# The last of 32 node tiles: its remainder products move to the other PSUM bank, its sum starts beside them, VectorE normalises it

## The chip, the cores and the metric

The kernel runs on one core of a Trainium2 chip. The metric is the device time of one execution in microseconds (us). Besides DMA, five engines take part: TensorE (PE, and PEld for its weight loads), VectorE (DVE), ScalarE (ACT), GpSimd (POOL) and SyncE (SP), which issues most DMAs. They run side by side, each its own list of instructions in order, and wait for one another only through semaphores.

## The reference, cut to what matters

```
N, D = 4096, 256                       # x: N x D, adj: N x N, both float32
head = (adj > 0)
head = head / max(sqrt(sum(head * head, axis=-1)), 1e-12)
inc  = adj + head
edge = (inc @ x) / sum(inc, axis=-1)   # a row's degree divides its row
y    = x + edge
out  = (y - mean(y)) / sqrt(var(y) + 1e-5)     # over the 256 columns of a row
```

Each row of `out` depends on one whole row of `adj` and on all of `x`.

## The kernel before, in words

The 4096 rows are worked off as 32 tiles of 128 rows; tile t uses slot s = t % 2 of every double buffer. A tile of `adj` comes in four pieces, called quarters. For each quarter ACT counts signs and scales the input (`sign_quarter`, `scale_quarter`), DVE forms `inc` and transposes it (`inc_quarter`, `transpose_quarter`), and the transposed matrix is split for TensorE into a rounded high part (ACT rounds quarters 0, 2 and 3, POOL quarter 1, `round_quarter`) and the remainder (POOL, `low_quarter`, 2.27 us each).

TensorE multiplies a tile in three steps (`tile`): two native products (`native_products`), then `split_products`. There 30 chunks of the high part meet `x_split`, which holds x's high part and its remainder side by side, so that `edge[s][:, 0:256]` collects high times high and `edge[s][:, 256:512]` high times remainder (line 1124, 512 columns at a time). Then 30 chunks of the remainder meet x's high part, 256 columns each (line 1133), and are added into `edge[s][:, 256:512]`. `edge[0]` and `edge[1]` are one PSUM bank each. `hi_used` rises when the high products of a tile are done, `edge_ready` when its remainder products are.

After that a tile's tail runs. DVE has the degree of each row from `sums` and its inverse `rdeg`; `y_first` (line 719) computes y = edge[256:512] * rdeg + x, `y_second` (line 724) adds edge[0:256] * rdeg. `statistics`, `mean_variance` and `variance_eps` (lines 729 to 738) give mean and variance. POOL raises variance + eps to the power -0.5: inside `norm_of` for most tiles, in `rstd_of` (line 500) for tiles 28 to 31. DVE forms shift = -mean * rstd (`shift_of`, line 747), ACT computes y * rstd + shift (`normalise`, line 266), SP stores the tile (`store`, line 173).

There is no scheduler. The order of each engine's list is the order in which the code is written. Tiles 10 to 27 run in hardware loops on ACT, DVE and POOL (on TensorE and SP up to tile 29, with SP behind by some tiles); the last tiles are written out, and the change lies there. SP's list at the end is: store 27, load x rows of tile 29, store 28, load 30, store 29, load 31, store 30, store 31, then a wait until all stores have landed. A load of x rows into the one buffer `xres` waits until the y of the tile before is done (`y_ready`).

Of the kernel before, what the change touches and what calls it, by code (L numbers as in the profile page):

```python
# [5 lines left out]
def gnn_resnorm_kernel(nc: bass.Bass, x: bass.AP, adj: bass.AP, out: bass.AP):  # L6
# [3 lines left out]
    ALU = mybir.AluOpType  # L10
# [28 lines left out]
    with ctx:  # L39
# [6 lines left out]
        def sem(name):  # L46
            return ctx.enter_context(nc.semaphore(name))
# [70 lines left out]
        edge_ready = sem("edge_ready")  # L118
        dve_step = sem("dve_step")
        y_ready = sem("y_ready")  # L120
        var_ready = sem("var_ready")
        rstd_ready = sem("rstd_ready")
        shift_ready = sem("shift_ready")
# [32 lines left out]
        @block.sync  # L156
        def _(sp):
            def load_quarter(t, s, k, reuse):
                if reuse:

                    sp.wait_ge(inc_ready, G * t - 2 * G + k + 1)
                for g in PORT_ORDER:
                    load_piece(sp, t, s, k, g)

            def load_residual(t, s, reuse):
                if reuse:

                    sp.wait_ge(y_ready, t)
                sp.dma_start(xres, x_rows[t]).then_inc(xres_in[s], 16)

            def store(t, s):
                sp.wait_ge(result_ready, t + 1)
                sp.dma_start(out_rows[t], y[:, s, :]).then_inc(stored[s], 16)

            def load_x(c):
                for g in PORT_ORDER:
                    sp.dma_start(x_stage[SQ * g:SQ * (g + 1), X_AT[c]:X_AT[c + 1], :].rearrange("p (b l) d -> p b (l d)", l=2),
                                 x_v[g, :, X_AT[c] // 2:X_AT[c + 1] // 2, :]).then_inc(x_in[c], 16)

            def load_x_native():  # L180
                for g in PORT_ORDER:
                    sp.dma_start(x_native[SQ * g:SQ * (g + 1), :, :].rearrange("p (b l) d -> p b (l d)", l=2),
                                 x_v[g, :, SPLIT // 2:B // 2, :]).then_inc(x_native_in, 16)

            for k in range(G):
                for g in (0, 1):
                    load_piece(sp, 0, 0, k, g)
            load_x_native()
            for k in range(G):
                load_quarter(1, 1, k, False)  # L190
            load_x(0)
            load_x(1)
            load_x(2)
            load_x(3)
            for k in range(G):
                load_quarter(2, 0, k, True)
            load_residual(0, 0, False)
            for k in range(G):
                load_quarter(3, 1, k, True)
            for t in range(4, 6):  # L200
                for k in range(G):
                    load_quarter(t, t % 2, k, True)
                if t == 5:
                    store(0, 0)
                load_residual(t - 3, 1 - t % 2, True)
            with sp.Fori(3, PAIRS) as u:
                for s in range(2):
                    t = 2 * u + s
                    for k in range(G):
                        load_quarter(t, s, k, True)  # L210
                    store(t - 5, 1 - s)
                    load_residual(t - 3, 1 - s, True)
            for t in range(TILES - 3, TILES):
                store(t - 2, t % 2)
                load_residual(t, t % 2, True)
            for t in range(TILES - 2, TILES):
                store(t, t % 2)
            for s in range(2):
                sp.wait_ge(stored[s], 16 * PAIRS)

        @block.scalar
        def _(act):
# [41 lines left out]
            def normalise(t, s):  # L264
                act.wait_ge(shift_ready, t + 1)
                nc.scalar.activation(y[:, s, :], y[:, s, :], ACT.Identity, scale=norm_rstd[:, s, G:G + 1],  # L266
                                     bias=shift[:, s:s + 1]).then_inc(result_ready, 1)
# [201 lines left out]
            round_quarter(31, 1, 3)  # L469
            normalise(29, 1)  # L470
            normalise(30, 0)
            normalise(31, 1)

        @block.gpsimd
        def _(pool):
# [22 lines left out]
            def rstd_of(t, s):  # L498
                pool.wait_ge(var_ready, t + 1)
                nc.gpsimd.tensor_tensor(norm_rstd[:, s, G:G + 1], count_var[:, s, G:G + 1], powers[:, G:G + 1],  # L500
                                        ALU.pow).then_inc(rstd_ready, 1)
# [17 lines left out]
            def round_quarter(t, s, q, own=True, reuse=True, staged=False):  # L519

                if staged:

                    pool.wait_ge(edge_ready, t - 1)
                    pool.wait_ge(x_lo_by_dve, X_PIECES)
                elif own and reuse:

                    pool.wait_ge(hi_used, t - 1 - FIRST_SPLIT)
                if own:
                    pool.wait_ge(incT_ready, G * t + q + 1)
                nc.gpsimd.tensor_scalar(hi_of(s, q), incT[:, s, 0:SPLIT, q, :], 1.0, 1.0,  # L530
                                        ALU.mult, ALU.mult).then_inc(hi_by_pool, 1)
# [94 lines left out]
            norm_of(31, 1)  # L626
            low_quarter(30, 0, 0)
            round_quarter(30, 0, 1)
            low_quarter(30, 0, 1)
            low_quarter(30, 0, 2)  # L630
            low_quarter(30, 0, 3)
            rstd_of(28, 0)
            low_quarter(31, 1, 0)
            round_quarter(31, 1, 1)
            low_quarter(31, 1, 1)
            low_quarter(31, 1, 2)
            low_quarter(31, 1, 3)
            rstd_of(29, 1)
            rstd_of(30, 0)
            rstd_of(31, 1)  # L640

# [1 line left out]
        def _(dve):  # L643
# [53 lines left out]
            def degree(t, s):  # L697
                dve.wait_ge(summed, t + 1)
                step(nc.vector.scalar_tensor_tensor(deg_pick[:, :], sums[s][:, 0:G], 1.0, own_quarter[:, :],
                                                    ALU.mult, ALU.mult, accum_out=deg[:, :]))  # L700
# [35 lines left out]
            def variance_eps(t, s):  # L736
                dve.wait_ge(dve_step, steps_to(t + 1))
                nc.vector.tensor_scalar(count_var[:, s, G:G + 1], mean_var[:, s, 1:2], EPS, None,
                                        ALU.add).then_inc(var_ready, 1)

            def shift_of(t, s, alone=0):

# [274 lines left out]
            variance_eps(29, 1)  # L1017
            transpose_quarter(31, 1, 3)
            shift_of(28, 0, alone=1)
            degree(30, 0)  # L1020
            inverse_degree(30, 0)
            y_first(30, 0, 15)
# [1 line left out]
            statistics(30, 0)  # L1024
            mean_variance(30, 0)
            variance_eps(30, 0)
            shift_of(29, 1, alone=2)
            degree(31, 1)
            inverse_degree(31, 1)
            y_first(31, 1, 15)  # L1030
            y_second(31, 1)
            statistics(31, 1)
            mean_variance(31, 1)
            variance_eps(31, 1)
            shift_of(30, 0, alone=3)
            shift_of(31, 1, alone=4)

        @block.tensor
        def _(pe):
# [68 lines left out]
                    last = native_matmul(s, SPLIT + n, x_native[:, n, :], n == 0, False)  # L1108
                last.then_inc(native_done, 1)

            def split_products(t, s, first, middle):

                t_split = t - FIRST_SPLIT
                pe.wait_ge(hi_by_act, len(ACT_HI) * (t_split + 1))
                pe.wait_ge(hi_by_pool, len(POOL_HI) * (t_split + 1))
                if first:

                    pe.wait_ge(x_lo_by_dve, X_PIECES)
                for b in range(SPLIT):
                    if ("hi", b) in middle:  # L1120
                        middle["hi", b]()

                    for c0, c1 in ((0, D), (D, 2 * D)) if b == 0 else ((0, 2 * D),):
                        last = nc.tensor.matmul(edge[s][:, c0:c1], inc_split[s][:, 0, b, :, :].rearrange("p q j -> p (q j)"),  # L1124
                                                x_split[:, b, :, :].rearrange("p h d -> p (h d)")[:, c0:c1],
                                                start=False, stop=False)
                last.then_inc(hi_used, 1)

                pe.wait_ge(lo_by_pool, G * t_split + G)
                for b in range(SPLIT):  # L1130
                    if ("lo", b) in middle:
                        middle["lo", b]()
                    last = nc.tensor.matmul(edge[s][:, D:2 * D], inc_split[s][:, 1, b, :, :].rearrange("p q j -> p (q j)"),  # L1133
                                            x_split[:, b, 0, :], start=False, stop=(b == SPLIT - 1))
                last.then_inc(edge_ready, 1)

            def tile(t, s, middle, first=False):

                native_products(t, s, middle)
                split_products(t, s, first, middle)  # L1140

            pe.wait_ge(consts_ready, 1)
            sum_early(0, 0)
# [48 lines left out]
                    tile(t, s, {SUMS_AT: lambda: sum_quadrants(t, s)})  # L1192
            for s in range(2):
                t = TILES - 2 + s
                tile(t, s, {SUMS_AT: lambda: sum_quadrants(t, s, signs=False)})


_INS = ["x", "adj"]
# [19 lines left out]
```

## Time and profile before

| | us |
|---|---|
| device time, median of 3 runs (lowest to highest) | 413.46 (413.26 to 413.9) |
| the profiled execution, its own time | 412.91 |
| its span, first to last instruction | 411.1 |
| time outside the span | 1.81 |
| TensorE busy | 390.0 (95%) |
| ACT, DVE, POOL busy | 373.6, 361.5, 343.7 |

The table's busy times are sums over the whole span. The granted TensorE clock is a mean 0.999 of full speed. A tile takes 11.55 us in the steady part. In the timelines below, the first column is the start in us from the span's start, the second the time from the first start to the last end of the merged instructions, the last number after x their count.

### The profile page before, as it was taken

Reading aid. Unit: us, or ns where it says so; the run is one execution under the profiler, and the core shown is the slowest. Engines: PE = TensorE matmul, PEld = TensorE weight load, DVE = VectorE, ACT = ScalarE, POOL = GpSimd, SP = SyncE. Lnnn points to the kernel's source line nnn. Section 1 sums busy time; section 2 is a strip of 40 time slices with the busy share of each in tenths; the row PEclk is TensorE's granted clock in tenths of the full one; section 3 lists DMA queues with packets and bytes.
Section 4 is the critical chain, followed back from the end, with each engine's and each line's share of the span. In section 5 each row is a group of like instructions: output and inputs, shape, how many; then the busy total and the mean of one; then the engine's idle time right before and its main releaser. Section 6 shows DMA issues by size and latency. Waiting matters only on the chain.

```text
span 411.1 us, 8801 instructions
## 1 busy us (share of the span) xinstructions
PE 390.0 (95%) x2216; PEld 342.5 (83%) x2216; DVE 361.5 (88%) x750; ACT 373.6 (91%) x512; POOL 343.7 (84%) x214
## 2 busy tenths in 40 slices
PE   0789999999999999999999999999999999999994
PEld 0778888788888888888888888888888888888884
DVE  0799798999999999999999999999999999999922
ACT  4975999999999999999999999999999999998421
POOL 2210589898999999999999999999999999999960
PEclk9999999999999999999999999999999999999999
DMA  8999996776767766677666666777676666670010
GB/s 232 259 235 257 269 266 171 219 219 183 229 193 209 212 204 192 211 215 217 195 211 202 197 205 192 205 214 219 197 213 197 198 209 185 208 211 26 26 53 26
DMA packets 36178, 79.94 MB, mean 194 GB/s; under 512 B 9536, under 2 KB 17728, under 8 KB 36160
## 3 DMA queue, kind: packets, MB, share of 16 engines
q1 hardware_dynamic: 35776, 78.68, 66.7%
q10 hardware_dynamic: 384, 1.05, 0.9%
q8 instruction: 8, 0.13, 0.1%
q14 instruction: 10, 0.08, 0.1%
HBM read 75.50 MB, written 4.19 MB: 194 GB/s over the span
## 4 chain that ended last, share of the span: by engine, by line
PE 53%; ACT 6%; issue 5%; DVE 4%; POOL 1%; DMA 1%; SPq 0%; POOLq 0%; ACTq 0%; DVEq 0%
PE edge L1124 32%; PE edge L1133 17%; PE edge L1075 4%; ACT scaled L246 2%; DVE inc L671 2%; ACT inc_split L257 2%; ACT sign_out L235 2%; DVE incT L687 1%; POOL inc_split L516 1%; PE sums L1070 1%; DMA raw<-in_adj_dram 1%; ACT rows L266 0%; SPq L154 0%; POOL small L500 0%; DVE rows L719 0%
## 5 line engine op out<-in xcount | busy, mean ns | idle before, releaser
L516 POOL TENSOR_TENSOR inc_split<-incT,inc_split 128x960 fp32r<-128x960 f32 x120 | 269.2, 2267 | 5.3 <-ACT inc_split L257 2.1
L1124 PE MATMUL edge<-x_split,inc_split 128*128 128x512 f32 (+1 forms) x930 | 222.4, 392 | 0.9 <-ACT inc_split L257 0.9
L1124 PEld LDWEIGHTS edge<-x_split,inc_split 128*128 128x128 f32 x930 | 168.0, 188 | 34.7 <-ACT inc_split L257 2.7
L671 DVE SCALAR_TENSOR_TENSOR inc<-raw,scaled 128x1024 f32<-128x1024 f32 x128 | 154.5, 1208 | 4.9 <-ACT scaled L246 4.4
L687 DVE STREAM_TRANSPOSE incT<-inc 128x1024 f32<-128x1024 f32 x128 | 156.3, 1230 | 0.7
L246 ACT ACTIVATE scaled<-raw,small 128x1024 f32<-128x1024 f32 x128 | 141.2, 1106 | 4.8 <-POOL small L535 3.3
L235 ACT ACTIVATE sign_out<-raw 128x1024 int8<-128x1024 f32 x128 | 133.6, 1045 | 1.3 <-DMA raw<-in_adj_dram 1.3
L1133 PEld LDWEIGHTS edge<-x_split,inc_split 128*128 128x128 f32 x900 | 112.0, 191 | 2.4
L1133 PE MATMUL edge<-x_split,inc_split 128*128 128x256 f32 x900 | 113.1, 283 | 0.0
L257 ACT CAST inc_split<-incT 128x960 fp32r<-128x960 f32 x90 | 86.2, 983 | 0.3 <-DVE incT L687 0.2
L535 POOL TENSOR_TENSOR small<-small 128x1 f32<-128x1 f32 x16 | 8.8, 552 | 38.6 <-DVE small L653 38.6
L496 POOL TENSOR_TENSOR small<-small 128x5 f32<-128x5 f32 x28 | 32.9, 1176 | 8.4 <-DVE small L659 7.9
L266 ACT ACTIVATE rows<-rows,small 128x256 f32<-128x256 f32 x32 | 19.2, 601 | 20.6 <-DVE small L747 20.6
L1075 PE MATMUL edge<-x_native,incT 128*128 128x256 f32 x128 | 33.6, 383 | 1.9 <-DVE incT L687 1.1
L530 POOL TENSOR_SCALAR inc_split<-incT 128x960 fp32r<-128x960 f32 x30 | 30.1, 1003 | 0.8 <-PE edge L1124 0.8
L1075 PE MATMUL edge<-x_stage,incT 128*128 128x256 f32 x120 | 28.3, 386 | 0.0
L1075 PEld LDWEIGHTS edge<-x_native,incT 128*128 128x128 f32 x128 | 21.9, 190 | 4.4 <-DVE incT L687 2.7
L719 DVE SCALAR_TENSOR_TENSOR rows<-edge,small,rows 128x256 f32<-128x256 f32 x30 | 14.3, 478 | 12.6 <-PE edge L1133 10.5
L1075 PEld LDWEIGHTS edge<-x_stage,incT 128*128 128x128 f32 x120 | 22.0, 190 | 3.2 <-DMA x_stage<-in_x_dram 0.6
L235 ACT ACTIVATION_READ_ACCUMULATOR sign_out<-raw 128x1 f32 x128 | 24.1, 188 | 0.0
L1049 PEld LDWEIGHTS sums<-small,quad_sum 128*128 128x128 f32 x28 | 5.5, 221 | 12.8 <-issue 7.1
L1049 PE MATMUL sums<-small,quad_sum 128*128 128x1 f32 x28 | 5.1, 252 | 11.7 <-ACT sign_out L235 11.7
(37 smaller groups left out, 136.3 us busy)
## 6 DMA issues: line engine op xcount, KB each, us to landing
raw<-in_adj_dram SPq DMA_DIRECT2D x504, 128.0 KB, 2.6
rows<-in_x_dram SPq DMA_DIRECT2D x32, 128.0 KB, 2.1
out_dram<-rows SPq DMA_DIRECT2D x32, 128.0 KB, 1.7
x_stage<-in_x_dram SPq DMA_DIRECT2D x12, 256.0 KB, 10.4
raw<-in_adj_dram ACTq DMA_DIRECT2D x8, 128.0 KB, 5.2
x_stage<-in_x_dram SPq DMA_DIRECT2D x4, 192.0 KB, 14.6
x_native<-in_x_dram SPq DMA_DIRECT2D x4, 64.0 KB, 5.9
```

The source lines that it names most:

```text
L235: nc.scalar.activation(sign_out[:, q % 2, :], raw[:, s, q, :], ACT.Sign, scale=SIGN_SCALE, bias=SIGN_BIAS, accum_out=part_sums[:, s, 1, q: ...
L246: nc.scalar.mul(scaled[q % 2][:, :], raw[:, s, q, :], norm[:, s, q:q + 1]).then_inc(scaled_ready, 1)
L257: nc.scalar.copy(hi_of(s, q), incT[:, s, 0:SPLIT, q, :]).then_inc(hi_by_act, 1)
L266: nc.scalar.activation(y[:, s, :], y[:, s, :], ACT.Identity, scale=norm_rstd[:, s, G:G + 1], bias=shift[:, s:s + 1]).then_inc(result_ready, 1)
L496: nc.gpsimd.tensor_tensor(norm_rstd[:, s, :], count_var[:, s, :], powers[:, :], ALU.pow).then_inc(norm_ready, 1)
L516: nc.gpsimd.tensor_tensor(lo_of(s, q), incT[:, s, 0:SPLIT, q, :], hi_of(s, q).bitcast(fp32), ALU.subtract).then_inc(lo_by_pool, 1)
L530: nc.gpsimd.tensor_scalar(hi_of(s, q), incT[:, s, 0:SPLIT, q, :], 1.0, 1.0, ALU.mult, ALU.mult).then_inc(hi_by_pool, 1)
L671: nc.vector.scalar_tensor_tensor(inc[:, q, :], raw[:, s, q, :], 0.0, scaled[q % 2][:, :], ALU.is_gt, ALU.add, accum_out=part_sums[:, s, 0, ...
L687: nc.vector.transpose(incT[:, s, :, q, :].rearrange("p (b l) j -> p b l j", l=2), inc[:, q, :].rearrange("p (b j l) -> p b l j", j=SQ, l=2 ...
L1075: return nc.tensor.matmul(edge[s][:, 0:D], incT[:, s, b, :, :].rearrange("p q j -> p (q j)"), x_of_b, start=start, stop=stop)
L1124: last = nc.tensor.matmul(edge[s][:, c0:c1], inc_split[s][:, 0, b, :, :].rearrange("p q j -> p (q j)"), x_split[:, b, :, :].rearrange("p h ...
L1133: last = nc.tensor.matmul(edge[s][:, D:2 * D], inc_split[s][:, 1, b, :, :].rearrange("p q j -> p (q j)"), x_split[:, b, 0, :], start=False ...
```

## The change

On TensorE the 30 remainder products of tile 31 are written to `edge[0][:, 0:256]`, the first of them with start=True, instead of being added into `edge[1][:, 256:512]`. They wait, besides for POOL, for `y_ready`, so that tile 30's sums have been read from that bank. The last high product closes its group.

On DVE `y_last` takes the place of `y_first` and `y_second` for tile 31: two operations that wait for `hi_used` only and read `edge[1]`, and a third that waits for `edge_ready` and adds `edge[0][:, 0:256] * rdeg`. `normalise_last` computes (y - mean) * rstd on DVE in one tensor_scalar, in place; tile 31 has no `shift_of` and no `normalise` on ACT. SP stores tile 31 behind a semaphore of its own, `last_ready`.

On POOL `rstd_of(28)` and `rstd_of(29)` move ahead of three `low_quarter` of tiles 30 and 31. On DVE `shift_of(29)` and `shift_of(30)` each move ahead of the degree of the next tile.

```
@@ sync @@
-            for t in range(TILES - 2, TILES):
-                store(t, t % 2)
+            store(TILES - 2, 0)
+            sp.wait_ge(last_ready, 1)
+            sp.dma_start(out_rows[TILES - 1], y[:, 1, :]).then_inc(stored[1], 16)
@@ scalar @@
             normalise(30, 0)
-            normalise(31, 1)
@@ gpsimd @@
             round_quarter(30, 0, 1)
+            rstd_of(28, 0)
             low_quarter(30, 0, 1)
             low_quarter(30, 0, 2)
             low_quarter(30, 0, 3)
-            rstd_of(28, 0)
             low_quarter(31, 1, 0)
             round_quarter(31, 1, 1)
+            rstd_of(29, 1)
             low_quarter(31, 1, 1)
             low_quarter(31, 1, 2)
             low_quarter(31, 1, 3)
-            rstd_of(29, 1)
             rstd_of(30, 0)
@@ vector @@
+            def y_last(t, s, u):
+                dve.wait_ge(hi_used, t - FIRST_SPLIT + 1)
+                dve.wait_ge(xres_in[s], 16 * (u + 1))
+                dve.wait_ge(stored[s], 16 * u)
+                after(t, 2)
+                step(nc.vector.scalar_tensor_tensor(y[:, s, :], edge[s][:, D:2 * D], rdeg[:, :], xres,
+                                                    ALU.mult, ALU.add))
+                after(t, 3)
+                nc.vector.scalar_tensor_tensor(y[:, s, :], edge[s][:, 0:D], rdeg[:, :], y[:, s, :],
+                                               ALU.mult, ALU.add).then_inc(last_part, 1)
+                dve.wait_ge(edge_ready, t + 1)
+                dve.wait_ge(last_part, 1)
+                nc.vector.scalar_tensor_tensor(y[:, s, :], edge[1 - s][:, 0:D], rdeg[:, :], y[:, s, :],
+                                               ALU.mult, ALU.add).then_inc(y_ready, 1)
+            def normalise_last(t, s, u):
+                dve.wait_ge(rstd_ready, 4)
+                dve.wait_ge(stored[s], 16 * u)
+                nc.vector.tensor_scalar(y[:, s, :], y[:, s, :], mean_var[:, s, 0:1], norm_rstd[:, s, G:G + 1],
+                                        ALU.subtract, ALU.mult).then_inc(last_ready, 1)
...
-            y_first(31, 1, 15)
-            y_second(31, 1)
+            y_last(31, 1, 15)
             statistics(31, 1)
             mean_variance(31, 1)
             variance_eps(31, 1)
-            shift_of(30, 0, alone=3)
-            shift_of(31, 1, alone=4)
+            normalise_last(31, 1, 15)
@@ tensor, split_products @@
-                                                start=False, stop=False)
+                                                start=False, stop=(last_tile and b == SPLIT - 1))
                 pe.wait_ge(lo_by_pool, G * t_split + G)
+                lo_out = edge[s][:, D:2 * D]
+                if last_tile:
+                    pe.wait_ge(y_ready, t)
+                    lo_out = edge[1 - s][:, 0:D]
...
-                    last = nc.tensor.matmul(edge[s][:, D:2 * D], inc_split[s][:, 1, b, :, :].rearrange("p q j -> p (q j)"),
-                                            x_split[:, b, 0, :], start=False, stop=(b == SPLIT - 1))
+                    last = nc.tensor.matmul(lo_out, inc_split[s][:, 1, b, :, :].rearrange("p q j -> p (q j)"),
+                                            x_split[:, b, 0, :], start=(last_tile and b == 0), stop=(b == SPLIT - 1))
```

VectorE's list before, from the shift of tile 29 to the end. The tile `rows` holds y and the x rows, `edge1` is tile 31's bank, `small` holds the one-column values.

```order
L747 TENSOR_SCALAR small<-small 128x1 [waits rstd_ready]
L699 SCALAR_TENSOR_TENSOR small<-sums1,small 128x4 [waits summed]
L704 RECIPROCAL small<-small 128x1 [waits dve_step]
L719 SCALAR_TENSOR_TENSOR rows<-edge1,small,rows 128x256 [waits stored1,dve_step,xres_in1,edge_ready]
L724 SCALAR_TENSOR_TENSOR rows<-edge1,small,rows 128x256 [waits dve_step]
L729 BN_STATS small<-rows 128x6 [waits y_ready]
L733 COPY small<-small 128x1 [waits dve_step]
L734 BN_AGGR small<-small 128x2
L738 TENSOR_SCALAR small<-small 128x1 [waits dve_step]
L747 TENSOR_SCALAR small<-small 128x1 [waits rstd_ready] x2
```

The same place on VectorE now, where the first row is the shift of tile 30 (line numbers of the changed kernel: 701 is the old 699, 771 the old 747):

```order
L771 TENSOR_SCALAR small<-small 128x1 [waits rstd_ready]
L701 SCALAR_TENSOR_TENSOR small<-sums1,small 128x4 [waits summed]
L706 RECIPROCAL small<-small 128x1 [waits dve_step]
L749 SCALAR_TENSOR_TENSOR rows<-edge1,small,rows 128x256 [waits stored1,dve_step,xres_in1,hi_used]
L752 SCALAR_TENSOR_TENSOR rows<-edge1,small,rows 128x256 [waits dve_step]
L756 SCALAR_TENSOR_TENSOR rows<-edge0,small,rows 128x256 [waits last_part,edge_ready]
L731 BN_STATS small<-rows 128x6 [waits y_ready]
L735 COPY small<-small 128x1 [waits dve_step]
L736 BN_AGGR small<-small 128x2
L740 TENSOR_SCALAR small<-small 128x1 [waits dve_step]
L762 TENSOR_SCALAR rows<-rows,small 128x256 [waits stored1,rstd_ready]
```

Behind the wait for `edge_ready` stood two 256-column operations, now one; at the end stood two shifts, now one 256-column tensor_scalar.

TensorE's list before, the last tile's products:

```order
L1075 MATMUL edge1<-x_native,incT 128x256 [waits y_ready,incT_ready]
L1075 MATMUL edge1<-x_native,incT 128x256
L1124 MATMUL edge1<-x_split,inc_split1 128x256 [waits hi_by_pool,hi_by_act]
L1124 MATMUL edge1<-x_split,inc_split1 128x256
L1124 MATMUL edge1<-x_split,inc_split1 128x512 x11
L1070 MATMUL sums1<-small,quad_sum 128x8 [waits dve_step,count_ready,incT_ready]
L1124 MATMUL edge1<-x_split,inc_split1 128x512 x18
L1133 MATMUL edge1<-x_split,inc_split1 128x256 [waits lo_by_pool]
L1133 MATMUL edge1<-x_split,inc_split1 128x256 x29
```

The end of the same stretch on TensorE now (1093 is the old 1070, 1147 the old 1124, 1161 the old 1133):

```order
L1147 MATMUL edge1<-x_split,inc_split1 128x256 [waits hi_by_pool,hi_by_act]
L1147 MATMUL edge1<-x_split,inc_split1 128x256
L1147 MATMUL edge1<-x_split,inc_split1 128x512 x11
L1093 MATMUL sums1<-small,quad_sum 128x8 [waits dve_step,count_ready,incT_ready]
L1147 MATMUL edge1<-x_split,inc_split1 128x512 x18
L1161 MATMUL edge0<-x_split,inc_split1 128x256 [waits y_ready,lo_by_pool]
L1161 MATMUL edge0<-x_split,inc_split1 128x256 x29
```

Count and order of the products are the same; the 30 of the remainder go to `edge0` and the first has one wait more.

## Rows read from the trace of the kernel before

**Rows 1.** Page, busy time of each engine, its share and instruction count.

```profile
PE 390.0 (95%) x2216; PEld 342.5 (83%) x2216; DVE 361.5 (88%) x750; ACT 373.6 (91%) x512; POOL 343.7 (84%) x214
```

**Rows 2.** Timeline of all engines from 403 us: start, us, instruction, [idle before].

```profile
405.46 0.48 DVE L719 SCALAR_TENSOR_TENSOR rows<-edge,small,rows 128x256 f32<-128x256 f32 x1 [7.42 <-PE edge L1133]
405.98 0.48 DVE L724 SCALAR_TENSOR_TENSOR rows<-edge,small,rows 128x256 f32<-128x256 f32 x1
406.50 0.43 DVE L729 BATCH_NORM_STATS2 small<-rows 128x6 f32<-128x256 f32 x1
...
407.24 0.15 DVE L738 TENSOR_SCALAR small<-small 128x1 f32<-128x1 f32 x1
407.31 0.20 DVE L747 TENSOR_SCALAR small<-small 128x1 f32<-128x1 f32 x1
407.47 0.55 POOL L500 TENSOR_TENSOR small<-small 128x1 f32<-128x1 f32 x1 [9.85 <-DVE small L738]
407.55 0.60 ACT L266 ACTIVATE rows<-rows,small 128x256 f32<-128x256 f32 x1 [9.56 <-DVE small L747]
408.06 0.21 DVE L747 TENSOR_SCALAR small<-small 128x1 f32<-128x1 f32 x1 [0.54 <-POOL small L500]
408.18 1.10 SPq L173 DMA_DIRECT2D out_dram<-rows  x2
408.31 0.60 ACT L266 ACTIVATE rows<-rows,small 128x256 f32<-128x256 f32 x1 [0.15 <-DVE small L747]
```

**Rows 3.** The stores' DMA issues from 385 us, ns min/median/max, and landing.

```profile
L173 SPq DMA_DIRECT2D out_dram<-rows x4: 343/344/349, 391.2 to 408.9; - x4
...
DMA to landing us min/median/max: 1.7/1.7/1.7
```

**Rows 4.** Timeline of PE from 374 us: tiles 29 to 31.

```profile
374.40 4.34 PE L1124 MATMUL edge<-x_split,inc_split 128*128 128x512 f32 x18
378.58 3.76 PE L1133 MATMUL edge<-x_split,inc_split 128*128 128x256 f32 x30
382.17 1.03 PE L1075 MATMUL edge<-x_native,incT 128*128 128x256 f32 x4
...
385.95 4.34 PE L1124 MATMUL edge<-x_split,inc_split 128*128 128x512 f32 x18
390.13 3.75 PE L1133 MATMUL edge<-x_split,inc_split 128*128 128x256 f32 x30
...
397.50 4.34 PE L1124 MATMUL edge<-x_split,inc_split 128*128 128x512 f32 x18
401.67 3.75 PE L1133 MATMUL edge<-x_split,inc_split 128*128 128x256 f32 x30
```

**Rows 5.** Timeline of POOL from 374 us.

```profile
378.22 0.99 POOL L530 TENSOR_SCALAR inc_split<-incT 128x960 fp32r<-128x960 f32 x1
...
388.71 1.00 POOL L530 TENSOR_SCALAR inc_split<-incT 128x960 fp32r<-128x960 f32 x1
389.79 6.80 POOL L516 TENSOR_TENSOR inc_split<-incT,inc_split 128x960 fp32r<-128x960 f32 x3
```

**Rows 6.** Timeline of DVE from 374 us.

```profile
378.54 0.12 DVE L738 TENSOR_SCALAR small<-small 128x1 f32<-128x1 f32 x1
...
389.18 0.12 DVE L738 TENSOR_SCALAR small<-small 128x1 f32<-128x1 f32 x1
...
390.66 0.16 DVE L704 RECIPROCAL small<-small 128x1 f32<-128x1 f32 x1
...
397.68 0.16 DVE L699 SCALAR_TENSOR_TENSOR small<-sums,small 128x4 f32<-128x4 f32 x1 [0.32 <-PE sums L1070]
```

**Rows 7.** Timeline of all engines, 390 to 400 us.

```profile
391.09 1.87 ACT L257 CAST inc_split<-incT 128x960 fp32r<-128x960 f32 x2
...
394.44 0.48 DVE L724 SCALAR_TENSOR_TENSOR rows<-edge,small,rows 128x256 f32<-128x256 f32 x1
...
398.40 0.43 SPq L169 DMA_DIRECT2D rows<-in_x_dram  x1
```

More of the change, by code:

```diff
@@ L120, in gnn_resnorm_kernel @@
         y_ready = sem("y_ready")
+        last_part = sem("last_part")
+        last_ready = sem("last_ready")
         var_ready = sem("var_ready")
@@ L1019, in _ @@
             shift_of(28, 0, alone=1)
+            shift_of(29, 1, alone=2)
             degree(30, 0)
@@ L1026, in _ @@
             variance_eps(30, 0)
-            shift_of(29, 1, alone=2)
+            shift_of(30, 0, alone=3)
             degree(31, 1)
             inverse_degree(31, 1)
-            y_first(31, 1, 15)
-            y_second(31, 1)
+            y_last(31, 1, 15)
             statistics(31, 1)
@@ L1109, in native_products, with split_products @@
                 last.then_inc(native_done, 1)
-            def split_products(t, s, first, middle):
+            def split_products(t, s, first, middle, last_tile):
                 t_split = t - FIRST_SPLIT
@@ L1132, in split_products, with tile @@
                         middle["lo", b]()
-                    last = nc.tensor.matmul(edge[s][:, D:2 * D], inc_split[s][:, 1, b, :, :].rearrange("p q j -> p (q j)"),
-                                            x_split[:, b, 0, :], start=False, stop=(b == SPLIT - 1))
+                    last = nc.tensor.matmul(lo_out, inc_split[s][:, 1, b, :, :].rearrange("p q j -> p (q j)"),
+                                            x_split[:, b, 0, :], start=(last_tile and b == 0), stop=(b == SPLIT - 1))
                 last.then_inc(edge_ready, 1)
-            def tile(t, s, middle, first=False):
+            def tile(t, s, middle, first=False, last_tile=False):
                 native_products(t, s, middle)
-                split_products(t, s, first, middle)
+                split_products(t, s, first, middle, last_tile)
             pe.wait_ge(consts_ready, 1)
@@ L1194, in _ @@
                 t = TILES - 2 + s
-                tile(t, s, {SUMS_AT: lambda: sum_quadrants(t, s, signs=False)})
+                tile(t, s, {SUMS_AT: lambda: sum_quadrants(t, s, signs=False)}, last_tile=(s == 1))
 _INS = ["x", "adj"]
```

## The prediction

> **What bounds the kernel now.** I read the page's busy row first: TensorE is busy 390.0 of the 411.1 us span, more than any other engine [rows 1]. Then TensorE's timeline at the end: tile 30's remainder products start at 390.13 and tile 31's at 401.67, 11.54 us apart, and within each tile one group starts as the last ends [rows 4]. So up to 401.67 + 3.75 = 405.42 the end of the kernel is set by TensorE alone. Nothing in the change takes a product away, so this part can only stay or grow.
>
> Then the timeline of all engines behind 405.42 [rows 2]. From there one chain sets the end. VectorE starts at 405.46 with the first half of y, at 405.98 with the second, at 406.50 with the statistics; the variance stands at 407.24 + 0.15 = 407.39; POOL computes rstd from 407.47 to 408.02; VectorE forms the shift from 408.06; ACT normalises from 408.31 to 408.91; SP issues the last store at 408.9 and it lands 1.7 us after [rows 2, 3]. Nothing overlaps: each engine has been idle for microseconds before it. A piece that leaves this chain comes off the time in full, and the reader is to see that the gain is bounded by it. The page's shares over the whole span don't tell that.
>
> **The change part by part.**
>
> *Remainder products to the other bank.* The 30 products are the same; only the target differs. For the price of changing bank I take the place where TensorE does so already: tile 29's remainder products go to bank 1 and tile 30's native products to bank 0, and they start at 378.58 and 382.17, that is 3.59 us for 30 products, 0.120 us each, with no gap [rows 4]. Cost 0. The additional wait for tile 30's y is over long before: that y stands at 394.44 + 0.48 = 394.92 [rows 7], the products come at 401.67. An extra wait instruction between the high and the remainder products is priced from the loop, where there is one and in the written-out tiles none: 374.40 to 378.58 in tile 29 and 385.95 to 390.13 in tile 30 are both 4.18 us [rows 4]. Cost 0.
>
> *y begins beside the products.* The high products end at 397.50 + 4.34 = 401.84 [rows 4]. Two operations of 0.48 us, 0.52 us from start to start [rows 2], end at about 402.9, 2.5 us ahead of TensorE's end: hidden, and without that cover each would cost its 0.52. They need the x rows of tile 31, whose load is issued at 398.40 and takes 0.43 us to issue [rows 7]; it moves forward, see below. Behind 405.42 stands one operation instead of two: the row pair 405.46 and 405.98 says that 0.52 us goes. That first operation has four waits before and the new one behind the products two; it starts 0.04 us after TensorE's end already [rows 2, 4], so fewer waits can give next to nothing, and I take 0.
>
> *VectorE normalises.* Before, from rstd's end at 408.02 to the end of y it is 0.04 + 0.25 (408.06 to 408.31) + 0.60 = 0.89 us [rows 2]. Now it is 0.04 + X, where X is one 128x256 tensor_scalar with two per-row scalars. The trace has none of that shape. From below: the one-column shift on the same engine takes 0.21 us, and this cannot take less [rows 2]. From above: 0.60 us, what ACT takes for the same values, and on VectorE itself 0.48 us for three operands of that width. The nearest row is the statistics, which stream the same 256 columns of the same tile from one source: 0.43 us [rows 2]. I take X = 0.43, with 0.21 and 0.60 as ends. The saving is 0.85 - X = 0.42 us (0.64 to 0.25). The store's issue stood 0.02 us behind ACT's end; I keep that behind VectorE, and the 1.7 us landing, the same for all four last stores [rows 3].
>
> By the Trainium skill, "VectorE: DVE Perf Modes", the perf-mode tier table, a float32 `tensor_scalar` with source and result in SBUF processes two elements per cycle (1227 against 2293 ns for 2048 elements). An estimate from these two figures takes 0.13 us off 256 elements, which would make X 0.30 and the sum 0.13 us larger; no row here shows the mode. It is a rival below.
>
> *rstd and shift sooner.* `rstd_of(28)` now stands behind POOL's rounding of tile 30, which ends at 378.22 + 0.99 = 379.21; its variance stands at 378.54 + 0.12 = 378.66, so POOL does not wait. `rstd_of(29)`: POOL is there at 389.71, the variance at 389.30 [rows 5, 6]. Each takes about 0.55 us [rows 2] and pushes three remainder quarters back. Tile 31's end then goes from 389.79 + 6.80 = 396.59 to about 397.15, and TensorE wants them at 401.67: 4.5 us of cover. In tile 30 it only changes places with the three quarters, so tile 31's first quarter starts as before. On VectorE the shift of tile 29 moves ahead of a reciprocal at 390.66, whose result is not used before tile 30's products end at 393.88 [rows 4, 6]; the shift of tile 30 waits for rstd at about 397.7 and moves the degree at 397.68 by some 0.3 us, with 3.9 us to spare before 401.84. ACT normalises tile 29 as soon as its casts end at 392.96 [rows 7] instead of behind 397. SP's queue gains by it: store 29 no longer holds the x rows of tile 31 until 398.40; they go once tile 30's y stands, about 394.95. Store 30 leaves the end of the queue too, but it didn't hold the last store: its issue at 408.18 took 0.34 and the last followed ACT at 408.9 [rows 2, 3]. Worth for the end: 0.
>
> *Sum.* 0.52 + 0.42 = 0.94 us off the profiled execution: 412.91 - 0.94 = 411.97. The 1.81 us outside its span stay. The median of the three runs, 413.46, is 0.55 above the profiled one, and the same step from there gives 412.52; I forecast 412.5. The ends of X give 412.3 and 412.7.
>
> **The rivals.** About 0.2%, 0.83 us, is what a measurement of this kernel can tell from no change.
>
> 1. *VectorE runs the normalisation at double rate.* Its mechanism is a tensor_scalar of 256 columns that costs some 128 columns. Between the one-column row of 0.21 and the 256-column row of 0.43, half of the way is 0.32; the sum is 1.05 and the time 412.4. For it: one source only, no PSUM. Against: the statistics are one-source too and take 0.43.
>
> 2. *Part of the first saving is not had.* The bank's first two additions are not hidden because the high products' semaphore comes late or the y of the last tile waits for x rows or a store; or X is ACT's 0.60 and more. If one of the two early operations lands behind the end of the products, 0.52 comes back and 0.42 is left: 413.0. Against it are 2.5 us of cover. With X = 0.60 alone: 0.77 off, 412.7. Both read as no change. That the change does nothing at all, since the last store's landing is stretched by as much, gives 413.5.
>
> 3. *Slower: the remainder products pace worse in the other bank.* VectorE reads bank 1 while TensorE writes bank 0, and the first product starts a new sum behind one more wait. The place is 401.67 to 405.42. The price if every product took the 0.283 us that the profile's group gives as the mean of one, instead of the 0.120 at which they follow each other, would be 30 x 0.163 = 4.9 us, the time 413.46 + 3.9 = 417.4. It decides from 0.94 / 30 = 31 ns per product on. Against: TensorE changes bank between tiles with no gap [rows 4], and VectorE reads one bank while TensorE writes the other in every tile.
>
> **How the numbers follow.** Forecast (X about 0.43) 0.40; double rate 0.27; one part not had, 0.12; X as on ACT, 0.08; nothing moved, 0.08; slower 0.05. Faster by over 0.2% are the first two, 0.67, less 0.05 because the forecast's 0.94 is only 0.1 us from the bound and the three runs lie 0.64 us apart: 0.62. Within 0.2%: 0.12 + 0.08 + 0.08 + 0.05 = 0.33. Slower 0.05. The range takes in X's ends (412.3 to 412.7), half the runs' spread on either side, 0.32, and reaches towards the case of 413.0: 411.95 to 413.25.
>
> **What would show it.** In the changed profile TensorE should end at about 405.4 with 30 remainder products 0.120 us apart; two y operations should lie near 401.9 to 402.9, then a single one near 405.46; the statistics near 405.98 instead of 406.50; rstd on POOL near 406.95; a 128x256 tensor_scalar near 407.54 of 0.3 to 0.45 us; the last store's issue near 408.0; store 30 near 398.6. The span should be near 410.2. It is wrong if the products end later than 405.5, if the first y operations start behind 404, if POOL or ACT wait in tiles 30 and 31 for something new, or if the tensor_scalar takes over 0.6 us. A time above 412.9 with these rows in place would say that the runs' scatter hides the gain.

## The result: 0.23% faster, by the chain behind the last product

| | before | changed |
|---|---|---|
| median of 15 runs each, us | 413.53 | 412.8 |
| lowest to highest | 413.09 to 414.17 | 411.8 to 413.97 |
| ratio, 95% interval | | 0.9977 (0.9967 to 0.9986) |
| profiled execution: time, span | 412.91, 411.1 | 412.79, 411.0 |

The ratio is 0.95 us (0.58 to 1.36); the medians differ by 0.73 us. The two profiled executions differ by only 0.12 us, and that is the first thing to understand. The end of the changed kernel, in the timeline of all engines from 401 us (start, us, instruction, [idle before]):

```profile
402.52 3.75 PE L1161 MATMUL edge<-x_split,inc_split 128*128 128x256 f32 x30
402.72 0.48 DVE L749 SCALAR_TENSOR_TENSOR rows<-edge,small,rows 128x256 f32<-128x256 f32 x1 [3.83 <-PE edge L1147]
403.24 0.48 DVE L752 SCALAR_TENSOR_TENSOR rows<-edge,small,rows 128x256 f32<-128x256 f32 x1
406.31 0.48 DVE L756 SCALAR_TENSOR_TENSOR rows<-edge,small,rows 128x256 f32<-128x256 f32 x1 [2.59 <-PE edge L1161]
406.83 0.43 DVE L731 BATCH_NORM_STATS2 small<-rows 128x6 f32<-128x256 f32 x1
...
407.57 0.15 DVE L740 TENSOR_SCALAR small<-small 128x1 f32<-128x1 f32 x1
407.80 0.55 POOL L502 TENSOR_TENSOR small<-small 128x1 f32<-128x1 f32 x1 [9.71 <-DVE small L740]
408.38 0.41 DVE L762 TENSOR_SCALAR rows<-rows,small 128x256 f32<-128x256 f32 x1 [0.67 <-POOL small L502]
408.83 0.34 SPq L220 DMA_DIRECT2D out_dram<-rows  x1
```

Against [rows 2]: two y operations now lie beside the 30 products, one behind them. The shift and ScalarE's 0.60 us are gone, a tensor_scalar of 0.41 us is there. All later readings use two lengths. The *stretch* runs from the start of the first VectorE operation behind the end of the products to the start of the last store's issue; the *landing* from there to the span's end, so it is more than the 1.7 us of the DMA itself. The spans are taken to a hundredth for it, 411.11 us before and 411.00 us changed. Before, the last store's issue is the second of the two in the row at 408.18, so it starts at 408.18 + 1.10 - 0.34 = 408.94. The stretch fell from 408.94 - 405.46 = 3.48 us to 408.83 - 406.31 = 2.52 us, the landing is 2.17 us in both. That is 0.96 us off the end (5.65 to 4.69), inside the ratio's interval and close to its 0.95. The interval is wide, so a meeting this close is in part chance.

But the products of tile 31 start at 402.52 instead of 401.67 [rows 4], 0.85 us later, and that hides the gain in the pair of profiles. The remainder products of tiles 11 and 12 in the changed kernel's timeline of TensorE:

```profile
170.85 3.76 PE L1161 MATMUL edge<-x_split,inc_split 128*128 128x256 f32 x30
...
183.09 3.75 PE L1161 MATMUL edge<-x_split,inc_split 128*128 128x256 f32 x30
```

Here 12.24 us lie between two tiles that are 11.53 us apart in the kernel before (170.76 and 182.29); every engine's list is the same there in both kernels. Just ahead of it ScalarE waits for a load of `adj`:

```profile
170.81 1.06 ACT L238 ACTIVATE sign_out<-raw 128x1024 int8<-128x1024 f32 x1 [0.65 <-DMA raw<-in_adj_dram]
```

In the kernel before the same operation starts at 170.00 without a wait, so a load of `adj` came some 0.7 us late in this one execution. Of the 0.85 us, 0.09 was there at tile 11 already (170.85 against 170.76), and 0.05 came behind tile 12. Whether the pair differs for this reason, or because of the change, had to be tested.

### The profile page after: what moved, and what is told of

The parts are those of the page before. It is cut to its first block, busy times and chain, and to the rows that moved or that the text cites. A ratio compares the mean times of both kernels' runs of the same rounds, so it can differ in the third digit from the quotient of the medians.

```text
span 411.0 us, 8804 instructions
## 1 busy us (share of the span) xinstructions
PE 392.0 (95%) x2216; PEld 344.9 (84%) x2216; DVE 362.1 (88%) x751; ACT 373.0 (91%) x511; POOL 343.8 (84%) x214
## 4 chain that ended last, share of the span: by engine, by line
PE 48%; ACT 7%; issue 6%; POOL 4%; DVE 2%; DMA 2%; SPq 1%; POOLq 0%; ACTq 0%; DVEq 0%
PE edge L1147 29%; PE edge L1161 15%; PE edge L1098 4%; POOL inc_split L518 3%; ACT sign_out L238 3%; ACT scaled L249 2%; DMA raw<-in_adj_dram 2%; ACT inc_split L260 1%; SPq L156 1%; DVE inc L673 1%; PE sums L1093 1%; DVE incT L689 1%; ACT rows L269 1%; POOL inc_split L532 0%; POOL small L502 0%
```

## The experiments

Unless another is said, ratios are to the kernel before on the same chip. Stretches and landings are those of one profiled execution of each version.

**The bank and the early y alone.** Against the changed kernel:

```
-            normalise_last(31, 1, 15)
+            shift_of(30, 0, alone=3)
+            shift_of(31, 1, alone=4)      # and normalise(31, 1) on ScalarE, rstd and shifts in their old places
```

> Only the remainder products in the other bank with y started beside them; ScalarE normalises tile 31 as before, rstd and shift in their old places. Chain theory: one 256-column operation leaves the chain behind the products, so first operation behind the products to last store's issue falls from 3.47 us to 2.95 us, and the time by 0.52 us (ratio 0.9987). Rival, that the bank change costs TensorE time: the 30 products take more than 3.75 us or tile 31 is longer than 11.55 us, and the time falls by less. Rival, that the early rstd carries the gain: no change.

The two ends of the stretch in its timeline:

```profile
406.00 0.48 DVE L756 SCALAR_TENSOR_TENSOR rows<-edge,small,rows 128x256 f32<-128x256 f32 x1 [2.59 <-PE edge L1161]
...
408.19 1.10 SPq L175 DMA_DIRECT2D out_dram<-rows  x2
```

The last store's issue starts 0.34 us before the pair's end: the stretch is 408.95 - 406.00 = 2.95 us, 0.53 less than before, as the chain theory says; the 30 products took 3.75 us. The ratio, 0.9993 (0.9982 to 1.0004), holds the expected 0.9987 but can't tell it from no change. The first rival falls, as the 30 products and the tile (402.21 - 390.67 = 11.54 us) are as long as before, and the second because the early rstd isn't in this version. With effects of half a microsecond the profile's stretch is the measurement, and the time only its control.

**VectorE's normalisation alone.** Products, y, rstd and shifts as before; `normalise_last` in place of tile 31's shift and ScalarE's operation.

> Only VectorE's normalisation of tile 31; products, y and the places of rstd and shift as before. Chain theory: shift 0.25 and ScalarE 0.60 give way to one operation of 0.41 us, so the first operation behind the products to the store's issue falls from 3.47 to 3.03 us, and the time by 0.43 us (ratio 0.9990). Rival, that the new operation or its store path costs what it saves: no change in that stretch.

Its timeline at the end:

```profile
406.44 0.48 DVE L721 SCALAR_TENSOR_TENSOR rows<-edge,small,rows 128x256 f32<-128x256 f32 x1 [7.42 <-PE edge L1162]
...
408.52 0.60 ACT L269 ACTIVATE rows<-rows,small 128x256 f32<-128x256 f32 x1 [9.54 <-DVE small L771]
409.03 0.41 DVE L762 TENSOR_SCALAR rows<-rows,small 128x256 f32<-128x256 f32 x1 [0.55 <-POOL small L502]
409.15 0.34 SPq L175 DMA_DIRECT2D out_dram<-rows  x1
409.54 0.43 SPq L220 DMA_DIRECT2D out_dram<-rows  x1
```

The stretch is 3.10 us, not 3.03. Tile 30's store is issued at 409.15, in the middle of tile 31's normalisation; the normalisation ends at 409.44 and the last store follows only at 409.54, its issue takes 0.43 instead of 0.34 us, and the landing is 411.81 - 409.54 = 2.27 instead of 2.17 us. So of the expected 0.43 us only 5.65 - 5.37 = 0.28 reached the end. Ratio 0.9998 (0.9985 to 1.0011), which shows neither a gain nor that there is none.

**rstd and shift sooner, alone.** The other two parts undone.

> Only rstd of tiles 28 and 29 and the shifts of 29 and 30 sooner. Chain theory: worth 0; the stretch from the first operation behind the products to the last store's issue stays 3.47 us, except that the shift of tile 30, 0.20 us, leaves VectorE's list in a place where it delayed nothing. Rival, that leaving the end's queues empty makes the last store sooner: 0.1 to 0.3 us less. Rival, that the move delays POOL and TensorE: remainder products of tile 30 or 31 start late and the time grows.

The stretch is 408.96 - 405.50 = 3.46 us, 0.02 less than before; ratio 0.9999 (0.9983 to 1.0014). Alone it is worth nothing that can be seen, and POOL and TensorE don't suffer: tile 31's products start at 401.71 here. The three parts alone come to 0.53 + 0.28 + 0.01 = 0.82 us with their landings, 0.14 less than the whole change's 0.96.

**The whole change without the sooner part.** The run with the normalisation alone raised the question whether it is worth something inside the change.

> The whole change without its third part: rstd of tiles 28 and 29 and the shifts of 29 and 30 in their old places, so that tile 30's shift comes behind tile 31's variance and its store is issued during tile 31's normalisation. If the early rstd is worth 0 in the whole change too: first operation behind the products to the last store's issue stays 2.52 us, and from there to the end 2.17 us. If it clears SyncE's queue for the last store, as the run with the normalisation alone suggests: 2.59 us (0.07 more) and some 2.26 us (0.09 more), together 0.16 us.

Its timeline at the end:

```profile
406.12 0.48 DVE L756 SCALAR_TENSOR_TENSOR rows<-edge,small,rows 128x256 f32<-128x256 f32 x1 [2.59 <-PE edge L1161]
...
408.20 0.41 DVE L762 TENSOR_SCALAR rows<-rows,small 128x256 f32<-128x256 f32 x1 [0.54 <-POOL small L502]
408.32 0.34 SPq L175 DMA_DIRECT2D out_dram<-rows  x1
408.70 0.43 SPq L220 DMA_DIRECT2D out_dram<-rows  x1
```

The same collision as in the run with the normalisation alone: stretch 408.70 - 406.12 = 2.58, landing 410.99 - 408.70 = 2.29, together 4.87 us where the changed kernel has 2.52 + 2.17 = 4.69. The sooner part is worth 0.18 us in this pair of profiles, 0.06 in the stretch and 0.12 behind it; the expectation with the queue cleared was 0.16. SyncE is busy with tile 30's store until 408.66, and the normalisation ends at 408.61. The load of x rows shows the longer issue too: 0.43 us in the kernel before, where it follows the store issued at 398.02 by 0.38 us [rows 7], and in the changed kernel, where it stands by itself:

```profile
395.80 0.33 SPq L171 DMA_DIRECT2D rows<-in_x_dram  x1
```

Whether the later landing comes from the longer issue or from two stores under way at once, these runs don't separate.

**No cover.** The first two y operations wait for all products:

```
-                dve.wait_ge(hi_used, t - FIRST_SPLIT + 1)
+                dve.wait_ge(edge_ready, t + 1)
                 dve.wait_ge(xres_in[s], 16 * (u + 1))
```

> The whole change, but the first two of the three y operations of tile 31 wait for the end of all products, so all three lie behind them. Chain theory: 2 x 0.52 = 1.04 us more than the whole change, so the first operation behind the products to the store's issue is 2.52 + 1.04 = 3.56 us, and the time stands at before + 0.1 us (within what can be measured). Rival, that the gain has another source than the cover: the time stays near the whole change's, 0.7 us below before.

```profile
407.10 0.48 DVE L749 SCALAR_TENSOR_TENSOR rows<-edge,small,rows 128x256 f32<-128x256 f32 x1 [7.42 <-PE edge L1161]
...
408.21 0.48 DVE L756 SCALAR_TENSOR_TENSOR rows<-edge,small,rows 128x256 f32<-128x256 f32 x1
...
410.72 0.34 SPq L220 DMA_DIRECT2D out_dram<-rows  x1
```

Stretch 410.72 - 407.10 = 3.62 us (the expectation was 3.56; the third operation starts 0.59 instead of 0.52 us behind the second). That is 1.10 us more than with the cover. Ratio 1.0011 (1.0000 to 1.0021). Three operations behind the products cost more than the two of before, and eat up the normalisation's gain: the hiding is what pays, the other bank by itself adds an operation.

**How a tensor_scalar's cost grows with its width.**

> The whole change, and behind its last operation on VectorE 24 more float32 tensor_scalar from SBUF to SBUF, on scratch data, each waiting for the one before: widths 128, 256, 512 and 1024; with two per-row scalars in place, with two constants in place, and with two constants into another buffer, twice each. Two elements per cycle (the rule): 0.53 us more from width 128 to width 1024 is 0.47 us, and each width's cost rises by 0.52 ns a column. One element per cycle: 1.04 ns a column, 0.93 us more from 128 to 1024. If the constants' forms take half and the per-row ones don't, the per-row scalars are what keeps the normalisation at 0.41 us; if all are alike at 0.52 ns a column, the 0.41 us is fixed cost of some 0.28 us and the double rate held. The whole time grows by the 24 operations only where they outlast the last store.

VectorE's timeline (L1065: two per-row scalars; L1069: two constants), one of each for three of the four widths:

```profile
407.92 0.35 DVE L1065 TENSOR_SCALAR inc<-inc,small 128x128 f32<-128x128 f32 x1
408.30 0.23 DVE L1069 TENSOR_SCALAR inc<-inc 128x128 f32<-128x128 f32 x1
...
409.73 0.41 DVE L1065 TENSOR_SCALAR inc<-inc,small 128x256 f32<-128x256 f32 x1
410.17 0.29 DVE L1069 TENSOR_SCALAR inc<-inc 128x256 f32<-128x256 f32 x1
...
414.95 0.81 DVE L1065 TENSOR_SCALAR inc<-inc,small 128x1024 f32<-128x1024 f32 x1
415.79 0.69 DVE L1069 TENSOR_SCALAR inc<-inc 128x1024 f32<-128x1024 f32 x1
```

From 128 to 1024 columns either form grows by 0.46 us, 0.51 ns a column, where the expectation has 0.47 us for two elements per cycle and 0.93 for one. VectorE's operations on two tensors don't go that fast: 256 columns of the y sum take 0.48 us and 1024 columns of `inc` 1.21 us, 0.95 ns a column (the first reads one of its tensors from PSUM). So the normalisation does run at about double their rate, and its 0.41 us are 0.28 us fixed and 0.13 for the columns. The two per-row scalars cost 0.12 us more than two constants at every width. With constants, it made no difference whether the result went in place or to another buffer.

**The kernel before once more**, to see whose the late products are.

> The kernel before, profiled once more. If the 0.85 us by which the changed kernel's profile has its last products later belong to the one execution, this one's products of tile 31 start off 401.67 us by some tenths up to 1.6 us, with the difference arising ahead of 190 us and at waits for a DMA, and 11.55 us a tile after that. If they belong to the changed kernel, this one starts them at 401.67 within 0.1 us. The stretch from 0.04 us behind the products to the store's issue is 3.48 us either way.

Tile 31's remainder products and the first operation behind them in its timeline:

```profile
402.40 3.75 PE L1133 MATMUL edge<-x_split,inc_split 128*128 128x256 f32 x30
406.19 0.48 DVE L719 SCALAR_TENSOR_TENSOR rows<-edge,small,rows 128x256 f32<-128x256 f32 x1 [7.42 <-PE edge L1133]
```

The same program has its last products 0.73 us later than in [rows 4]. They were 0.51 later already at tile 4, whose remainder products start at 87.48 against 86.97, and every tile behind 190 us took the same 11.55 us. So the same kernel varies by about as much as the pair of profiles differs. The stretch is 3.47 us.

**The changed kernel once more.**

> The changed kernel once more. Chain theory: 0.96 us below before (ratio 0.9977), its stretch behind the products 2.52 us, wherever its products end. Rival, that the change makes the part ahead of tile 28 later by 0.85 us: that start is again 0.8 us or more later than before's, and the ratio nearer 0.9997.

Ratio 0.9983 (0.9968 to 0.9999), that is 0.70 us and less than the first measurement's 0.95, with an interval that holds both; stretch 409.21 - 406.69 = 2.52 us. The products start at 402.90. Two more kernels that contain the whole change (the one with the widths, and the split store below) have them at 401.60 and 401.39, ahead of both profiles of the kernel before (401.67 and 402.40). Over the 13 profiles of this case the last products start between 401.39 and 403.31 us. That scatter is there already at tile 13, long before the change begins: from its remainder products to those of tile 31 every profile takes 207.80 to 207.92 us, 207.82 and 207.85 in the two of the kernel before, 207.89 and 207.80 in the two of the changed one. The rival that the change makes the end's start later falls. What sets the start is only partly seen: in the first profile of the changed kernel most of it is the late load, for the offsets ahead of tile 4 no run here isolates the cause.

**A split store, and one copy less.**

```
-                nc.vector.tensor_copy(stats_seen[:, :], stats[:, 0:1])     # for tile 31
-            sp.dma_start(out_rows[TILES - 1], y[:, 1, :]).then_inc(stored[1], 16)
+            sp.dma_start(out_rows[TILES - 1][0:64], y[0:64, 1, :]).then_inc(stored[1], 16)
...
+            act.wait_ge(last_ready, 1)
+            act.dma_start(out_rows[TILES - 1][64:128], y[64:128, 1, :]).then_inc(half_stored, 16)
```

> The whole change, and two things more: the last tile's one-column copy between statistics and their aggregate is left out (it holds the chain for 0.07 us), and the last store is issued as two halves of 64 rows, one by SyncE and one by ScalarE's queue, at the same moment. If the landing's 1.7 us shrinks with the bytes: 0.1 to 0.3 us less from issue to the end, in all 0.2 to 0.4 us below the changed kernel, ratio to before 0.9970. If it is a fixed time: 0.07 us less in all. If the second queue is slower: the end comes later than the changed kernel's by as much.

Its timeline at the end, and then its DMA issues there (KB each, us to landing):

```profile
405.18 0.48 DVE L761 SCALAR_TENSOR_TENSOR rows<-edge,small,rows 128x256 f32<-128x256 f32 x1 [2.59 <-PE edge L1166]
...
407.63 0.55 SPq L221 DMA_DIRECT2D out_dram<-rows  x1
407.64 0.57 ACTq L478 DMA_DIRECT2D out_dram<-rows  x1
```

```profile
out_dram<-rows SPq DMA_DIRECT2D x1, 64.0 KB, 2.0
out_dram<-rows ACTq DMA_DIRECT2D x1, 64.0 KB, 2.3
```

The copy's 0.07 us is gone (stretch 2.45), but each issue takes 0.55 us or more instead of 0.34, the halves land 2.0 and 2.3 us after their issue where the whole took 1.7, and the landing is 2.76 instead of 2.17 us. Ratio 0.9994 (0.9979 to 1.0008). By the Trainium skill, "DMA: Bandwidth & Descriptors", its rules for kernel authors, two transfers to disjoint partition halves are not worth making, since both are spread over the same 16 engines. This run agrees in the direction: half the bytes each, and 0.3 to 0.6 us later; it doesn't show that reason.

**rstd without POOL.** The longest piece left in the stretch of 2.52 us is the 0.85 us between the aggregate's end and the normalisation's start, 0.55 of them POOL's power. Two versions take it out:

```
-            variance_eps(31, 1)          # and rstd_of(31, 1) on POOL
+            nc.scalar.activation(table_load[:, :], powers[:, 0:1], ACT.Sqrt)      # behind normalise(30, 0): loads the table
+            act.wait_ge(dve_step, steps_to(TILES))
+            nc.scalar.activation(deviation[:, :], mean_var[:, 1, 1:2], ACT.Sqrt,
+                                 bias=small[:, 66:67]).then_inc(deviation_ready, 1)
...
+            dve.wait_ge(deviation_ready, 1)
+            nc.vector.reciprocal(norm_rstd[:, 1, G:G + 1], deviation[:, :]).then_inc(rstd_ready, 1)
```

> The whole change, with tile 31's rstd made another way: ScalarE takes the square root of variance + eps (eps as its per-row bias, its table loaded while it idles behind tile 30's normalisation), VectorE the reciprocal; POOL's power and VectorE's addition of eps fall away. From the end of the aggregate to the start of the normalisation the changed kernel takes 0.85 us (an addition, POOL 0.55 us, three hand-overs). Chain theory, with 0.20 us for a one-column ScalarE operation and 0.16 for the reciprocal: about 0.58 us, so the stretch behind the products is 2.25 us instead of 2.52 and the ratio to before about 0.9970. Rival, that ScalarE's small operation costs 0.4 us or more on this path: no gain over the change.

Its timeline from 398 us:

```profile
398.21 1.28 ACT L477 ACT_TABLE_LOAD   x1
...
405.50 0.48 DVE L762 SCALAR_TENSOR_TENSOR rows<-edge,small,rows 128x256 f32<-128x256 f32 x1 [2.59 <-PE edge L1168]
...
406.76 0.29 ACT L479 ACTIVATE small<-small 128x1 f32<-128x1 f32 x1 [7.04 <-DVE small L742]
407.08 0.16 DVE L1065 RECIPROCAL small<-small 128x1 f32<-128x1 f32 x1 [0.36 <-ACT small L479]
407.28 0.41 DVE L768 TENSOR_SCALAR rows<-rows,small 128x256 f32<-128x256 f32 x1
407.72 0.34 SPq L222 DMA_DIRECT2D out_dram<-rows  x1
```

Its stretch is 2.22 us, the table load lies in ScalarE's idle time, and the ratio is 0.9964 (0.9951 to 0.9977): median 411.93 against 413.66 us.

In the second version ScalarE uses `Abs_reciprocal_sqrt` and the reciprocal on VectorE falls away.

> As the square-root version, but ScalarE forms the reciprocal root of variance + eps in one operation and VectorE goes straight to the normalisation. Chain theory: 0.1 + 0.20 + 0.04 = 0.34 us from aggregate to normalisation instead of 0.85, the stretch behind the products 2.0 us and the ratio to before about 0.9965 (1.45 us below). Rival, that a table load lands in the chain: 1.28 us more, slower than the changed kernel. Rival, that what is saved behind the products is not seen in the time: ratio as the changed kernel's, 0.9977 or above.

Stretch 407.56 - 405.53 = 2.03 us, ratio 0.9963 (0.9949 to 0.9977). ScalarE's operation took 0.29 us, not 0.20, in both. By the stretches the two versions are 0.30 and 0.49 us better than the changed kernel (0.27 and 0.46 with the landings, 2.20 us in both); the interval of each ratio overlaps the changed kernel's, so the gain over it rests on the profile's rows, that over the kernel before on the time too.

## Why the prediction came out, step by step

*The end is a chain with no overlap, and only what leaves it counts.* It held: stretch plus landing went from 5.65 to 4.69 us, 0.96, with 0.94 forecast; the measured ratios are 0.95 and, the second time, 0.70 us. The forecast time, 412.5, is 0.3 below the median of 412.8, inside the range; taken from the 15 runs' median of before, 413.53, it would have been 412.6.

*The other bank costs TensorE nothing.* It held: 30 products in 3.75 us, tile to tile 402.52 - 390.97 = 11.55. Nothing of rival 3 was seen.

*Two y operations are hidden, 0.52 us goes.* It held: they end at 403.72, 2.55 us ahead of the products' end, and the part alone gave 0.53.

*X = 0.43.* It measured 0.41, but the step behind it failed. It took the statistics' row for the same kind of work, and came near by luck: the rate it missed (0.13 us for 256 columns) and the price of two per-row scalars that it missed (0.12) cancel. The widths show the rate of rival 1 and a fixed cost 0.12 us above that with constants. Rival 1 had the mechanism and missed the size (0.32): the half way between a one-column and a 256-column row leaves out what two per-row scalars cost. The estimate that the prediction worked out from the Trainium skill, "VectorE: DVE Perf Modes", the perf-mode tier table, 0.30, meets the form with constants (0.29), and the widths bear out the rate; the form that the kernel uses is the other one.

*rstd and shift sooner are worth 0.* This step failed. It asked whether store 30 held the last store in the kernel before, where 0.42 us lay between the end of its issue and the last; it had to ask it of the changed kernel, where the last store comes sooner by as much. Without the move, store 30 stands in its way, and 0.18 us of the gain is lost. The sum was right all the same, because it priced the normalisation as if the queue were free, and the move is what frees it. That the two fit was luck: the prediction had no such reason for the move.

*The products should end at about 405.4, or the prediction is wrong.* As a test this was badly put. They ended at 406.27, and in the second profile of the kernel before at 402.40 + 3.75 = 406.15. A point on the clock of one execution carries everything ahead of it; a length within the end of the program does not.

## What to carry to other kernels

At the end of a program, where one chain runs with idle engines on either side, count hand-overs and operations behind the last product and take out those that don't need it: a partial sum in another bank lets most of the last read-out run beside the products. A shortened chain moves its last transfer closer to the one ahead of it in the same queue, so an edit worth nothing in the old program can be needed in the new one. When the effect is smaller than the runs' scatter, compare lengths inside the changed stretch, not start times.

## What was not expected of the hardware

- Two per-row scalars make a VectorE tensor_scalar 0.12 us longer than two constants, at every width from 128 to 1024 columns (0.41 against 0.29 us at 256).
- A store issued 0.4 us behind another on the same queue takes 0.43 instead of 0.34 us to issue, and the program's end comes 0.10 to 0.12 us later after it (2.27 and 2.29 instead of 2.17 us).
- Two halves of a 128 KB store on two queues at once land later (2.0 and 2.3 us) than the whole on one (1.7 us).
- ScalarE's one-column square root with a per-row bias takes 0.29 us, against 0.55 us for POOL's power.
